# Layer 1 ahead of its attention loop: low parts of queries and keys behind the first maxima, squares in two buffers, last value tile ahead of the last maxima

## The edit

The low parts of groups 0 and 1 of layer 1 are a step of their own on VectorE (`lows`). For group 0 it stands behind the first maxima and the sum of the squares of tile (1, 2); for group 1 it stands behind `rows` of group 0. The squares go to two buffers in turn, so `square` waits for the sum of two tiles before. `v(3)` stands ahead of the maxima of query tile 3, and `q(1), k(1)` behind them.

```diff
-            s += [Q(1, t)[0] for t in range(1, TT)] + [("rope", 0, 3), ("rms", 1, 0), ("square", 1, 1)]
-            s += [("occupy", 14, 4), q(0), k(0), ("stack", l, 0), ("rms", 1, 1), ("square", 1, 2), v(0), maximum(0, 0), v(1), ("rms", 1, 2),
-                  ("square", 1, 3), maximum(0, 1), ("rms", 1, 3), v(2), maximum(0, 2), q(1), k(1), maximum(0, 3),
-                  ("exp_table", l)]
-            s += [v(3), ("rows", l, 0, next(ring)), ("stack", l, 1), maximum(1, 0), ("rope", 1, 1), ("rope", 1, 2),
-                  ("rope", 1, 3), ("occupy", 7, O_BANK), maximum(1, 1)]
+            s += [Q(1, t)[0] for t in range(1, TT)] + [("rope", 0, 3), ("rms", 1, 0), ("square", 1, 1), ("square", 1, 2)]
+            s += [("occupy", 14, 4), q(0), k(0), ("rms", 1, 1), ("square", 1, 3), v(0), maximum(0, 0), ("rms", 1, 2),
+                  ("lows", l, 0, 0), ("lows", l, 0, 1), ("stack", l, 0), v(1), maximum(0, 1), ("rms", 1, 3), v(2),
+                  maximum(0, 2), v(3), maximum(0, 3), q(1), k(1), ("exp_table", l)]
+            s += [("rows", l, 0, next(ring)), ("lows", l, 1, 0), ("lows", l, 1, 1), ("stack", l, 1), maximum(1, 0),
+                  ("rope", 1, 1), ("rope", 1, 2), ("rope", 1, 3), ("occupy", 7, O_BANK), maximum(1, 1)]
...
+        qk_bank = {x[1:4]: x[4] for x in steps if x[0] in ("q", "qT")}
...
-                    if half or t:
-                        act.wait_ge(*sum_ready.at(divmod(half * TT + t - 1, TT)))
+                    if half * TT + t > 1:
+                        act.wait_ge(*sum_ready.at(divmod(half * TT + t - 2, TT)))
                     act.wait_ge(*nat_ready.at((half, t)))
-                    act.activation(row[:, 1, :], qk_nat[half][:, t, :], ACT.Square, scale=float(HD) ** -0.5
+                    act.activation(row[:, t % 2, :], qk_nat[half][:, t, :], ACT.Square, scale=float(HD) ** -0.5
...
-                elif kind in ("q", "qT"):
-                    l, g, i, b = step[1:]
+                elif kind == "lows" or kind == "q" or kind == "qT" and step[2] > 1:
+                    l, g, i = step[1:4]
+                    b = qk_bank[l, g, i]
                     dve.wait_ge(*qk_high_done.at((l, g, i)))
                     dve.tensor_tensor(qk_low[:, g, i, :], bank[b], qk_high[:, g, i, :].bitcast(F32), ALU.subtract
                                       ).then_inc(*qk_ready.post((l, g, i)))
...
-                    dve.tensor_reduce(ssum[:, i, :], row[:, 1, :].rearrange("p (h d) -> p h d", d=HD), AX.X, ALU.add
+                    dve.tensor_reduce(ssum[:, i, :], row[:, t % 2, :].rearrange("p (h d) -> p h d", d=HD), AX.X, ALU.add
```

## The program it belongs to

```python
h = modulate(rmsnorm(x, norm1_w), sh_msa, sc_msa)
qkv = (h @ qkv_w.T).reshape(B, N, 3, H, D)          # 16 heads of 32
q, k, v = (qkv[:, :, 0], qkv[:, :, 1], qkv[:, :, 2])
q = rmsnorm(q, q_norm_w)
k = rmsnorm(k, k_norm_w)
q_r, k_r = apply_rope3d(q[..., :ROPE_DIM], k[..., :ROPE_DIM], positions)
q = jnp.concatenate([q_r, q[..., ROPE_DIM:]], axis=-1)   # and k alike
attn = softmax(jnp.einsum('bnhd,bmhd->bhnm', q, k) * scale)
o = jnp.einsum('bhnm,bmhd->bnhd', attn, v).reshape(B, N, C)
```

## Where the time went without the edit

| | |
|---|---|
| time, median of 3 runs | 486.8 us |
| the three runs | 485.83, 544.66, 486.8 us |
| profiled execution: its own time | 487.83 us |
| profiled execution: span of the slowest core | 486.0 us (cores 481.1 to 486.0) |
| TensorE busy | 448.1 us (92%) |
| VectorE busy | 278.7 us (57%) |
| ScalarE busy | 199.5 us (41%) |
| GpSimd busy | 123.4 us (25%) |

### Profiler output for the unedited kernel

One profiled execution on the slowest core, in us unless ns is written; L12 is line 12 of the kernel. 1 busy time (PEld: TensorE's weight loads), 2 busy tenths in 40 slices (PEclk: granted clock), 3 DMA queues, 4 the chain that ended last, 5 costly groups with the idle time before them and its releaser, 6 DMA issues.

```text
span 486.0 us, 6147 instructions; the slowest of 8 cores (481.1 to 486.0 us)
## 1 busy us (share of the span) xinstructions
PE 448.1 (92%) x2261; PEld 296.9 (61%) x2261; DVE 278.7 (57%) x355; ACT 199.5 (41%) x326; POOL 123.4 (25%) x124
## 2 busy tenths in 40 slices
PE   1779999999998999999989898899999799999996
PEld 0557664333475888888758764343337478888874
DVE  1467845757565954534446787876646166614225
ACT  1371135567427523322373344554672464102000
POOL 5421005113222500200138699345231100000000
PEclk9979999999998999999999998898999689999999
DMA  7949921536407283142052054276340614300002
GB/s 199 293 148 246 207 70 58 131 87 168 140 15 246 25 305 130 29 162 86 1 194 88 1 131 111 47 192 153 67 151 25 217 43 146 114 1 0 1 0 86
DMA packets 30759, 54.87 MB, mean 113 GB/s; under 512 B 3637, under 2 KB 4917, under 8 KB 30730
## 3 DMA queue, kind: packets, MB, share of 16 engines
q1 hardware_dynamic: 29722, 54.40, 39.5%
q10 hardware_dynamic: 1008, 0.08, 0.1%
HBM read 40.71 MB, written 1.05 MB: 86 GB/s over the span
## 4 chain that ended last, share of the span: by engine, by line
PE 67%; issue 12%; DVE 8%; POOL 3%; DMA 3%; ACT 2%; POOLq 2%; SPq 1%; DVEq 1%; ACTq 0%
PE psum L609 10%; PE psum L610 9%; PE psum L611 9%; PE psum L752 6%; PE psum L742 5%; PE psum L760 5%; PE psum L724 4%; DVE row_max L1075 3%; DMA raw<-in_qk 3%; PE psum L622 3%; PE psum L624 3%; PE psum L623 3%; POOL sinv L1140 2%; PE psum L775 2%; PE psum L776 2%
## 5 line engine op out<-in xcount | busy, mean ns | idle before, releaser
L1075 DVE TENSOR_REDUCE row_max<-psum 128x2 f32<-128x1024 f32 x64 | 75.0, 1216 | 19.5 <-PE psum L724 19.5
L930 ACT ACTIVATE probs<-psum 128x512 f32<-128x512 f32 x128 | 66.1, 605 | 40.1 <-PE psum L742 40.1
L609 PE MATMUL psum<-h_high,w_high 128*128 128x512 f32 (+1 forms) x184 | 74.5, 405 | 5.4 <-DVE h_low L1051 5.3
L610 PE MATMUL psum<-h_low,w_high 128*128 128x512 f32 (+1 forms) x184 | 73.0, 397 | 0.0
L611 PE MATMUL psum<-h_high,w_low 128*128 128x512 f32 (+1 forms) x184 | 72.8, 396 | 0.0
L609 PEld LDWEIGHTS psum<-h_high,w_high 128*128 128x128 f32 (+1 forms) x184 | 35.1, 191 | 16.0 <-issue 7.5
L622 PE MATMUL psum<-stacks,qk 128*128 128x512 f32 (+1 forms) x108 | 42.3, 392 | 0.2 <-DVE stacks L472 0.2
L624 PE MATMUL psum<-stacks,qk 128*128 128x512 f32 (+1 forms) x108 | 42.1, 390 | 0.0
L623 PE MATMUL psum<-stacks,qk 128*128 128x512 f32 (+1 forms) x108 | 42.1, 390 | 0.0
L742 PE MATMUL psum<-stacks 98*128 98x512 f32 x128 | 40.1, 433 | 0.3
L611 PEld LDWEIGHTS psum<-h_high,w_low 128*128 128x128 f32 (+1 forms) x184 | 35.0, 190 | 8.0
(11 more groups left out here) (131 smaller groups left out, 718.3 us busy)
## 6 DMA issues: line engine op xcount, KB each, us to landing
raw<-in_mod SPq DMA_DIRECT2D x12, 1024.0 KB, 5.3
stacks<-qk SPq DMA_DIRECT2D x96, 128.0 KB, 2.5
raw<-in_a SPq DMA_DIRECT2D x6, 1024.0 KB, 8.0
raw<-in_down SPq DMA_DIRECT2D x6, 1024.0 KB, 6.3
raw<-in_qk SPq DMA_DIRECT2D x4, 1024.0 KB, 11.5
raw<-in_v SPq DMA_DIRECT2D x2, 1024.0 KB, 7.6
raw<-in_proj SPq DMA_DIRECT2D x2, 1024.0 KB, 7.8
raw<-in_g SPq DMA_DIRECT2D x2, 1024.0 KB, 5.3
```

The lines of the kernel that those rows point to most:

```text
L609: pe.matmul(target, sh, mh, start=(i == 0), stop=False)
L610: pe.matmul(target, sh, ml, start=False, stop=False)
L930: act.activation(probs[:, kt % 2, h, :], bank[b], ACT.Exp, scale=SCALE).then_inc(*exped.post((l, g, kt, h)))
L1075: dve.tensor_reduce(row_max[:, g % 2, heads, qt], psum[:, b:b + 2, :], AX.X, ALU.max).then_inc(*max_read.post((l, g, qt, pair)))
```

## On the chip

Slower: a run takes 1.0% more time than it did.

| | before | after |
|---|---|---|
| time, median | 488.04 us (6 runs) | 492.56 us (6 runs) |
| lowest | 485.83 us | 491.27 us |
| ratio of the runs, 95% interval | | 1.0105 [1.0089, 1.0121] |
| profiled execution, cores | 481.1 to 486.0 us | 485.8 to 489.5 us |
| its granted clock, by core | 0.968 to 0.989 | 0.960 to 0.974 |

The changed kernel is about 5 us slower (1.0%). On the slowest core TensorE ran the same 2261 matmuls and yet was busy 4.9 us longer, and the granted clock was lower on both dies. So the loss is not only one of waits.

A forecast was written before the change was run, and what follows sets the result against it. TensorE nearly full up to the loop, then VectorE's chain of four reductions from 295 us, were taken as the bound. 1.29 - 0.3 = +1.0 us, mostly kept, took about 486.4 to 487.3 us; range 485.2 to 489.0 us.

The forecast's parts named there:

- The low parts of group 1, another 1.29 us, stand ahead of the four reductions: Loop start, VectorE: these low parts come between max_low and the four reductions leading the chain, adding 1.29 us.
- The transpose of the maxima comes about 0.3 us earlier: Before the loop: v(3) ahead fills TensorE's waits, the transpose then waits for VectorE's last reduction; about 0.3 us gained.
- The place of the limit: Before the transpose of the maxima: with the value tile moved away, the transpose waits for VectorE's last reduction.
- TensorE is nearly full in the loop, so most of the delay stays: In the loop: most of the +1.0 us at its start stays, from about 486.4 to 487.3 us.
- The squares in two buffers: Squares take waits from ScalarE, but sums stay in VectorE's order behind the ropes; nothing expected on the path.
- each boundary between groups loses a further 1 us, 490 us: Group boundaries: VectorE's later ropes and maxima make TensorE wait, a further 1 us each, about 490 us; no separate chance.
- the forecast of 1.0 us: Sum at the start of the loop: 1.29 us of group 1's low parts less 0.3 us from the earlier transpose.

## Review

### Why the prediction was wrong

The forecast was 487.3 us, within 485.2 to 489.0; measured were 492.6 us, a ratio of 1.0105 [1.0089, 1.0121]. The direction was right, slower by a little, the size was not.

**The main cause.** The loss is mostly TensorE's clock, brought down by a small delay on VectorE. VectorE's low parts of queries and keys of head group 1 (1.27 us) now stand behind the transpose of group 0's row maxima and ahead of four reductions (4.60 us) for which TensorE waits. With this one part of the change put into the old kernel alone, the time from the first transposes of queries to the end went from 206.5 to 210.5 us (median of the cores); the whole change made it 211.3 us. On two cores of the changed kernel on which filler transposes ahead of the loop kept TensorE's clock as before, the stretch to the first scores grew by 1.2 us, and by the maxima of the second group only 0.7 us of that was left. Most of the rest is TensorE's clock, which stood at the lower of its two levels (1.2 instead of 2.4 GHz) around the loop's start from 296 to 310 us instead of 299 to 307 us, and once more from 381 to 392 us, behind a projection that the change does not touch (times of one core, the first; seven of eight cores after had the second stretch, one of eight before).

**"The low parts of group 1, another 1.29 us, stand ahead of the four reductions."** Right: they took 1.27 us there, and the stretch from the transpose of the maxima to the first scores went from 4.04 to 5.57 us. With filler transposes on TensorE, so that its clock stayed full, it took 5.28 us, so 0.3 us of the 1.53 are clock.

**"The transpose of the maxima comes about 0.3 us earlier."** Wrong: it came 0.26 us later (18.56 to 18.82 us from the first transposes of the queries). The place of the limit was read rightly, VectorE's last reduction instead of the value tile. But that reduction starts later than forecast, because TensorE fills its banks later: the third value tile takes the bank of the first queries and now waits 0.26 us for their low part, which the forecast left out. On the only cores of either kernel that had full clock over this stretch, among them the one that the forecast was read from, it was the same: 16.98 us before and 17.18 us after. So this term was mis-sized by about 0.5 us.

**"TensorE is nearly full in the loop, so most of the delay stays."** This is the step that failed. It carried a delay of 1.0 us through at one to one and had no term for the clock. The first part of the loop took 0.91 us more at clock 0.54 instead of 0.68; with fillers ahead of it, the order of work unchanged, two cores had 0.67 there and took 10.2 us instead of 11.6 us. The last stage, from the projection on, took 121.09 us at clock 0.95 instead of 118.64 us at 1.00. Those 2.45 us are half of the loss.

**Why the last stage lost its clock.** It has two idle stretches of TensorE, of 1.14 and 1.39 us, in both kernels. With 20 filler transposes in them (of the identity, with a result that nobody reads), the changed kernel kept full clock and the stage took 118.7 us on every core, four of which began it at a distance from the clock's last rise to 2.4 GHz at which every core without fillers had lost the clock. Nothing of the change has to be there for the fall: the old kernel with 2.4 us of pure filler ahead of the projection had a low stretch behind it on 8 of 8 cores and took 491.3 us instead of 487.1 us, while the changed kernel with 9 fillers there had it on 1 of 8 instead of 7 of 8. By these traces the outcome goes with when the idle stretches come, counted from the clock's last rise. Without fillers in the last stage, every core whose projection began 55.0 to 55.5, 58.2 to 58.4 or 27.5 to 27.9 us after that rise had a low stretch behind it, and every core at 55.6 to 56.6 or 46.1 to 46.4 us had none; two cores at 30.3 us and single ones at 45.0 and 47.2 us had one, so it comes and goes with the distance rather than growing with it. This sorting was made after the fact; the two shifts by fillers are what tested it. The change moved the typical core from 56.0 to 55.1 us. The Trainium skill, "TensorE: Matmul & The Clock Gate", section "What's actually happening", says that what the gate looks at is free-running and that its transition points therefore vary. The traces agree in so far as the same two idle stretches were followed by a fall at 55.0 to 55.5 us and by none at 55.6 to 56.6 us. The order of the work decides whether there is an idle stretch, and its timing whether it costs anything.

**The squares in two buffers, and the other moves.** Two buffers for the squares were expected to bring nothing on the path, and no run shows that they do. They were not run alone. With the low parts of group 1 put back and all else kept, a core without a late low stretch took 206.9 us against 206.5 us before, so squares, value tile and low parts of group 0 together gain nothing that shows. ScalarE's waits for VectorE's sums did get shorter (2.9 instead of 10.2 us from 262 to 294 us on the first core).

**The rival "each boundary between groups loses a further 1 us, 490 us"** named a larger loss but the wrong place: on six of eight cores the stretch from the second group's maxima to the projection became about 0.3 us shorter (54.51 to 54.16 us on the first), and on the other two (55.8 and 57.4 us) the clock had fallen in it. That the forecast of 490 us lies nearer to the measured time is luck.

**How the 4.8 us split** can be estimated from these rows: 0.26 us up to the transpose of the maxima, 0.7 us of delay and 1.7 us of clock at the loop's start, -0.35 us in the loop, and 2.45 us of clock in the last stage. By that the order alone costs 0.6 us, which the forecast of 1.0 us would have covered, and the clock 4.2 us. The estimate rests on two cores for the loop's start, and no run kept the clock full throughout: fillers in the two new idle stretches ahead of the loop gave back only about 1.0 us, because the low stretch moved further on (55.8 instead of 54.2 us in the loop on five of six cores) instead of going away. So the split stays open to that extent.

### What to carry to other kernels

When work is moved on an engine that TensorE waits for, write down the new idle stretches of TensorE as well as the delay. Here 1.3 us of delay and 2.6 us of idle time ahead of the loop ended as 4.8 us. Before crediting or blaming a change, compare the granted clock by stage on all cores: here a stage that the change does not touch took 2% longer with the same instructions at clock 0.95, and a pure delay of 2.4 us in the old kernel showed that it was a side effect of timing. Work that can be done in any order belongs where it delays nobody: with these low parts ahead of the last reduction of the first group, as in the old order, the stretch to the first scores took 4.04 us, with them directly ahead of the split of the maxima 4.46 us, and behind it 5.57 us.

### What the runs showed of the hardware

- TensorE's clock fell to 1.2 GHz behind an idle stretch of no more than 1.14 us: on core 0 after, it ended at 380.0 us, transposes of 128 columns and matmuls of one column followed, and the clock fell at 381.6 us. A second one, of 1.39 us, ended at 386.8 us, and the low level lasted until 392 us. This happened on 7 of 8 cores of one kernel and on 1 of 8 of the other, with the same two idle stretches; the same work had come 0.9 us nearer to the clock's last rise.
- More work made a stage faster: 20 filler transposes took the last stage from 121.0 to 118.7 us. The Trainium skill, "TensorE: Matmul & The Clock Gate", section "HAM oscillation — how this bites in real kernels", advises for thin matmuls to restructure the loop so that TensorE stays warm instead of waiting for data between tiles. No run here restructures a loop, but the effect agrees: with its waits filled, the last stage ran at clock 1.00 instead of 0.95.
